# Expert routing with filler products on TensorE, a shorter chain on VectorE, eight row buffers, and 39 expert slots in place of 40

**Trace summary.** How to read it: one execution, slowest core, us unless ns; L and a number is a source line. 1 busy time by engine, 2 the same in 40 slices (tenths; PEclk the granted TensorE clock), 3 DMA queues, 4 the chain that set the end, 5 groups by cost and what they waited for, 6 DMA issues and landing times. The chain is left out here.

```text
span 996.9 us, 19647 instructions
## 1 busy us (share of the span) xinstructions
PE 875.0 (88%) x5265; PEld 300.6 (30%) x5266; DVE 773.6 (78%) x1134; ACT 636.1 (64%) x1213; POOL 153.3 (15%) x274
## 2 busy tenths in 40 slices
PE   4634799999999999999999999999998777727996
PEld 2310121212222222222212222222221366617996
DVE  6928799999999999999999999999990176653654
ACT  2230388888888888888888888888888411103443
POOL 4551000000000000000000000000000033332554
PEclk9775599999999999999999999999999767657998
DMA  4455141332414224142341423414233354226773
GB/s 116 173 161 185 51 121 48 105 88 77 130 50 111 85 77 122 51 118 75 86 116 49 127 70 92 110 48 134 62 89 123 113 174 139 77 85 205 220 211 88
DMA packets 61142, 108.65 MB, mean 109 GB/s; under 512 B 20027, under 2 KB 35774, under 8 KB 54993
## 3 DMA queue, kind: packets, MB, share of 16 engines
q1 hardware_dynamic: 51952, 90.88, 32.1%
q10 hardware_dynamic: 6336, 11.01, 3.7%
q0 software_dynamic: 2816, 6.32, 1.8%
HBM read 82.86 MB, written 25.84 MB: 109 GB/s over the span
## 5 line engine op out<-in xcount | busy, mean ns | idle before, releaser
L540 DVE TENSOR_REDUCE neg_max<-m_ps 128x1 f32<-128x1024 f32 x512 | 601.7, 1219 | 60.4 <-PE m_ps L602 59.0
L576 ACT ACTIVATE probs<-s_ps 128x512 f32<-128x512 f32 x1024 | 553.9, 598 | 138.1 <-PE s_ps L621 133.0
L621 PE MATMUL s_ps<-exp_q,exp_k 75*128 75x512 bf16 x1024 | 311.7, 386 | 3.6 <-ACT probs L576 3.6
L632 PE MATMUL o_ps<-probs,v_sb 128*9 128x512 f32 x2048 | 268.6, 596 | 0.9 <-ACT probs L576 0.7
L602 PE MATMUL m_ps<-max_k,max_q 56*128 56x512 bf16 x1024 | 171.4, 399 | 29.8 <-DVE neg_max L540 16.4
L621 PEld LDWEIGHTS s_ps<-exp_q,exp_k 75*128 75x128 bf16 x1024 | 60.3, 97 | 291.5 <-ACT probs L576 289.3
L515 POOL TENSOR_TENSOR neg_pieces<-neg_t,zero_row 128x32 bf16<-128x32 f32 x32 | 8.0, 251 | 632.9 <-DVE neg_t L546 632.9
L602 PEld LDWEIGHTS m_ps<-max_k,max_q 56*128 56x128 bf16 x1024 | 48.8, 93 | 180.6 <-issue 114.5
L632 PEld LDWEIGHTS o_ps<-probs,v_sb 128*9 128x9 f32 x2048 | 30.5, 88 | 106.4 <-ACT probs L576 89.7
L1165 DVE TENSOR_TENSOR pre<-h_ps,b_sb 128x512 f32<-128x512 f32 x40 | 27.7, 692 | 40.1 <-PE h_ps L1227 34.6
L1245 PE MATMUL y_ps<-w_sb,hid 128*128 x320 | 45.4, 285 | 2.0 <-ACT hid L1210 1.0
(11 more groups left out here) (115 smaller groups left out, 439.7 us busy)
## 6 DMA issues: line engine op xcount, KB each, us to landing
max_q<-q_parts SPq DMA_DIRECT2D x68, 192.0 KB
max_k<-k_parts SPq DMA_DIRECT2D x68, 192.0 KB
up<-w ACTq DMA_DIRECT2D x40, 256.0 KB, 3.1
exp_q<-q_parts SPq DMA_DIRECT2D x48, 192.0 KB
exp_k<-k_parts SPq DMA_DIRECT2D x48, 192.0 KB
ctx_raw<-ctx_sb SPq DMA_DIRECT2D x32, 256.0 KB, 3.2
raw<-ctx_raw SPq DMA_DIRECT2D x8, 1024.0 KB, 5.9
row_in<-sorted_rows SPq DMA_DIRECT2D x40, 128.5 KB, 2.9
```

The lines of the kernel that those rows point to most:

```text
L540: nc.vector.tensor_reduce(neg_max[:, hf, col:col + 1], m_ps[u % 2][:], mybir.AxisListType.XY, ALU.max, negate=True).then_inc(m_free, 1)
L576: nc.scalar.activation(probs[t % 2][:, j, :], s_ps[s_bank(par, n)][:], ACT.Exp, scale=QK_SCALE).then_inc(exp_done, 1)
L621: nc.tensor.matmul(s_ps[s_bank(par, n)][:], exp_k[par][0:SCORE_ROWS, j, kc * P:(kc + 1) * P], exp_q[par][0:SCORE_ROWS, j, hf * HALF:(hf + ...
L632: last = nc.tensor.matmul(o_ps[j * QUAD:j * QUAD + VW, :], v_sb[par][:, kc, j, :], probs[t % 2][:, j, :], start=(kc == 0), stop=(kc == TIL ...
```

**Starting point.**

- median of 3 runs: 999.35 us (998.83 to 1000.45)
- the profiled execution: 998.75 us, span 996.9 us
- PE busy: 875.0 us (88%)
- DVE busy: 773.6 us (78%)
- ACT busy: 636.1 us (64%)
- POOL busy: 153.3 us (15%)
- mean granted TensorE clock: 0.913 of full speed

**Reference program.**

```python
def _L0_ffn_ref(x, wr, br, w1, b1, w2, b2):
    scores = jnp.einsum('bsh,he->bse', x, wr) + br
    expert_id = jnp.argmax(scores, axis=-1)
    h = jnp.einsum('bsh,ehf->ebsf', x, w1) + b1[:, None, None, :]
    h = jax.nn.gelu(h, approximate=False)
    y = jnp.einsum('ebsf,efh->ebsh', h, w2) + b2[:, None, None, :]
    one_hot = jax.nn.one_hot(expert_id, E, dtype=x.dtype)
    out = jnp.einsum('ebsh,bse->bsh', y, one_hot)
    return out
x = L0_attn_x
x = x + _L0_attn_ref(_layernorm(x, axis=-1), L0_attn_Wq, L0_attn_Wk, L0_attn_Wv, L0_attn_Wo)
x = x + _L0_ffn_ref(_layernorm(x, axis=-1), L0_ffn_wr, L0_ffn_br, L0_ffn_w1, L0_ffn_b1, L0_ffn_w2, L0_ffn_b2)
```

**Change tried.**

- Expert slots: 39 in place of 40.
- TensorE: filler products `keep_warm(n)`, n bf16 products of 256 columns into a PSUM tensor that nobody reads: 6 after `transpose_rows`, 4 ahead of `rank_rows`, 24 at the end of each block, 8 and 100 around the final count. The router's bias and the start rows of the experts' ranges come in by one more product each.
- VectorE: the step with the bias, the addition of the start rows and the running f32 count with its cast go, and the Newton step of the norm has three operations in place of four.
- Each half has its own `rows` buffer (eight in place of two); the token numbers are copied into all of them at the start of the routing, and both `residual` and the sends use them. The transposed rows take the PSUM tensor of the transposed context, with waits that keep them apart.
- The loops of the routing are written out in Python on all engines.

```diff
 ROW = 2 * D + 1
-NSLOT = B * S // P + E
+NSLOT = B * S // P + E - 1
 BUFS = 8
...
-NORM_STEPS = 7
+NORM_STEPS = 6
...
     dve.reciprocal(rstd, tmp).then_inc(step, 1)
     dve.wait_ge(step, count + 3)
-    dve.tensor_tensor(tmp, rstd, rstd, ALU.mult).then_inc(step, 1)
+    dve.scalar_tensor_tensor(tmp, rstd, -0.5, rstd, ALU.mult, ALU.mult).then_inc(step, 1)
     dve.wait_ge(step, count + 4)
     dve.tensor_tensor(tmp, tmp, mv[:, :, 1], ALU.mult).then_inc(step, 1)
     dve.wait_ge(step, count + 5)
-    dve.tensor_scalar(tmp, tmp, -0.5, 1.5, ALU.mult, ALU.add).then_inc(step, 1)
+    dve.scalar_tensor_tensor(rstd, tmp, 1.5, rstd, ALU.add, ALU.mult).then_inc(step, 1)
     dve.wait_ge(step, count + 6)
-    dve.tensor_tensor(rstd, rstd, tmp, ALU.mult).then_inc(step, 1)
-    dve.wait_ge(step, count + 7)
...
-        rows = [sb(f"rows{p}", [P, BT, ROW]) for p in range(2)]
+        rows = [sb(f"rows{k}", [P, BT, ROW]) for k in range(2 * B)]
...
-        taken = sb("taken", [P, E])
+        slot_f = sb("slot_f", [P, BT])
+        plan_bf = sb("plan_bf", [P, E], BF16)
...
         a_ps = ps("a_ps", [P, HALF])
+        warm_ps = ps("warm_ps", [P, HALF])
         o_ps = ps("o3_ps", [P, BT, D])
-        n_ps = ps("n_ps", [P, HALF])
+        n_ps = a_ps
...
-        ROUTE_STEPS = 8
+        ROUTE_STEPS = 5
...
-            with pool.Fori(1, B) as b:
+            for b in range(1, B):
...
             nc.vector.tensor_copy(before_sb[:], before_f[:]).then_inc(consts, 1)
-            nc.vector.memset(taken[:], 0.0).then_inc(consts, 1)
+            nc.vector.tensor_scalar(plan_bf[:], plan_sb[:, 0:E], 1.0 / P, None, ALU.mult).then_inc(consts, 1)
             nc.vector.memset(taken_bf[:], 0.0).then_inc(consts, 1)
-            dve.wait_ge(consts, 3)
+            for k in range(NB):
+                nc.vector.tensor_copy(rows[k][:, :, 2 * D:ROW].bitcast(U32),
+                                      tokens_sb[:, BT * k:BT * (k + 1)].unsqueeze(2)).then_inc(consts, 1)
+            dve.wait_ge(consts, 3 + NB)
...
                 dve.wait_ge(o_ready, k + 1)
-                if not (isinstance(b, int) and b == 0):
-
-                    dve.wait_ge(sent[h], SENT * b)
-                nc.vector.tensor_tensor(rows[h][:, :, D:2 * D], o_ps[:], x_all[:, bass.ds(2 * BT * b + BT * h, BT), :],
+                nc.vector.tensor_tensor(rows[k][:, :, D:2 * D], o_ps[:], x_all[:, BT * k:BT * (k + 1), :],
                                         ALU.add).then_inc(res_ready, 1)
                 dve.wait_ge(res_ready, k + 1)
                 row_norms(nc.vector, norm_step, k * (NORM_STEPS + 1) + 1, var_ready, sqrt_done, k,
-                          rows[h][:, :, D:2 * D], stats, mv, rstd[:, :], norm_tmp[:, :], gate[:, :])
-                nc.vector.tensor_copy(rows[h][:, :, 2 * D:ROW].bitcast(U32), tokens_of(b, h))
+                          rows[k][:, :, D:2 * D], stats, mv, rstd[:, :], norm_tmp[:, :], gate[:, :])
                 for c in range(BT):
-                    nc.vector.tensor_scalar(rows[h][:, c, 0:D], rows[h][:, c, D:2 * D], mv[:, c, 0:1], rstd[:, c:c + 1],
+                    nc.vector.tensor_scalar(rows[k][:, c, 0:D], rows[k][:, c, D:2 * D], mv[:, c, 0:1], rstd[:, c:c + 1],
                                             ALU.subtract, ALU.mult).then_inc(xn_ready, 1)
-
-            def tokens_of(b, h):
...
                 dve.wait_ge(score_ready, k + 1)
-                nc.vector.tensor_tensor(score[:], score_ps, br_sb[:].unsqueeze(1).to_broadcast(wide), ALU.add).then_inc(route_step, 1)
+                nc.vector.tensor_reduce(best[:], score_ps, AX_X, ALU.max).then_inc(route_step, 1)
                 dve.wait_ge(route_step, s + 1)
+                nc.vector.tensor_tensor(score[:], score_ps, best[:].unsqueeze(2).to_broadcast(wide), ALU.is_equal).then_inc(route_step, 1)
+                dve.wait_ge(route_step, s + 2)
+                nc.vector.tensor_tensor(score[:], score[:], tie_sb[:].unsqueeze(1).to_broadcast(wide), ALU.mult).then_inc(route_step, 1)
+                dve.wait_ge(route_step, s + 3)
                 nc.vector.tensor_reduce(best[:], score[:], AX_X, ALU.max).then_inc(route_step, 1)
-                dve.wait_ge(route_step, s + 2)
-                nc.vector.tensor_tensor(score[:], score[:], best[:].unsqueeze(2).to_broadcast(wide), ALU.is_equal).then_inc(route_step, 1)
-                dve.wait_ge(route_step, s + 3)
-                nc.vector.tensor_tensor(score[:], score[:], tie_sb[:].unsqueeze(1).to_broadcast(wide), ALU.mult).then_inc(route_step, 1)
                 dve.wait_ge(route_step, s + 4)
-                nc.vector.tensor_reduce(best[:], score[:], AX_X, ALU.max).then_inc(route_step, 1)
-                dve.wait_ge(route_step, s + 5)
                 nc.vector.tensor_tensor(chosen[h][:], score[:], best[:].unsqueeze(2).to_broadcast(wide), ALU.is_equal).then_inc(chosen_ready, 1)
                 dve.wait_ge(chosen_ready, k + 1)
                 nc.vector.tensor_reduce(taken_add[:], chosen[h][:].rearrange("p c e -> p e c"), AX_X, ALU.add).then_inc(route_step, 1)
-                dve.wait_ge(route_step, s + 6)
-                nc.vector.tensor_tensor(taken[:], taken[:], taken_add[:], ALU.add).then_inc(route_step, 1)
                 dve.wait_ge(rank_ready, k + 1)
-                nc.vector.tensor_tensor(place[:], rank_ps, plan_sb[:, 0:E].unsqueeze(1).to_broadcast(wide), ALU.add).then_inc(route_step, 1)
-                dve.wait_ge(route_step, s + 8)
-                nc.vector.tensor_tensor(place[:], place[:], chosen[h][:], ALU.mult).then_inc(plan_step, 1)
-                dve.wait_ge(plan_step, 3 * k + 1)
-                nc.vector.tensor_copy(taken_bf[:], taken[:]).then_inc(plan_step, 1)
-                nc.vector.tensor_reduce(slot_f[:], place[:], AX_X, ALU.add).then_inc(plan_step, 1)
-                dve.wait_ge(plan_step, 3 * k + 3)
-                if not (isinstance(b, int) and b == 0):
+                nc.vector.tensor_tensor(place[:], rank_ps, chosen[h][:], ALU.mult).then_inc(plan_step, 1)
+                dve.wait_ge(route_step, s + 5)
+                nc.vector.tensor_tensor(taken_bf[:], taken_bf[:], taken_add[:], ALU.add).then_inc(plan_step, 1)
+                dve.wait_ge(plan_step, 2 * k + 2)
+                nc.vector.tensor_reduce(slot_f[:], place[:], AX_X, ALU.add).then_inc(slot_step, 1)
+                dve.wait_ge(slot_step, k + 1)
+                if b > 0:
                     dve.wait_ge(sent[h], SENT * b)
                 nc.vector.tensor_copy(slot[h][:], slot_f[:]).then_inc(slot_ready, 1)
...
-            with dve.Fori(1, B) as b:
+            for b in range(1, B):
...
                 pe.wait_ge(mixed_ready, k + 1)
+                if not (isinstance(b, int) and k == 0):
+
+                    pe.wait_ge(xn_copied, k)
...
+                pe.wait_ge(mixed_copied, k + 1)
                 for c in range(BT):
                     pe.wait_ge(xn_ready, BT * k + c + 1)
-                    last = nc.tensor.transpose(n_ps[:, c * P:(c + 1) * P], rows[h][:, c, 0:D], ident_sb[:])
+                    last = nc.tensor.transpose(n_ps[:, c * P:(c + 1) * P], rows[k][:, c, 0:D], ident_sb[:])
                 last.then_inc(xn_tp, 1)
...
                     pe.wait_ge(slot_ready, k)
+                nc.tensor.matmul(score_ps, before_f[0:1, 1, :], br_sb[0:1, :].unsqueeze(1).to_broadcast([1, BT, E]), start=True, stop=False)
                 for c in range(BT):
-                    last = nc.tensor.matmul(score_ps[:, c, :], xn_t[:, c * P:(c + 1) * P], wr_sb[:], start=True, stop=True)
+                    last = nc.tensor.matmul(score_ps[:, c, :], xn_t[:, c * P:(c + 1) * P], wr_sb[:], start=False, stop=(c == BT - 1))
                 last.then_inc(score_ready, 1)
...
                     nc.tensor.matmul(rank_ps[:, d:BT, :], before_sb[:, 1, :], chosen[h][:, 0:BT - d, :], start=False, stop=False)
+                nc.tensor.matmul(rank_ps, before_sb[:, 1, :], plan_bf[:].unsqueeze(1).to_broadcast([P, BT, E]), start=False, stop=False)
                 nc.tensor.matmul(rank_ps, before_sb[:, 1, :], taken_bf[:].unsqueeze(1).to_broadcast([P, BT, E]),
                                  start=False, stop=True).then_inc(rank_ready, 1)
-            pe.wait_ge(consts, 3)
+            pe.wait_ge(consts, 3 + NB)
+            warm = before_sb[:].rearrange("p a q -> p (a q)")
+
+            def keep_warm(n):
+
+                for _ in range(n):
+                    nc.tensor.matmul(warm_ps[:, 0:2 * P], before_sb[:, 1, :], warm, start=True, stop=True)
+
             def block_of(this, before, after):
                 transpose_rows(*before)
+                keep_warm(6)
                 score_rows(*before)
                 transpose_context(*this)
+                keep_warm(4)
                 rank_rows(*before)
                 times_wo(*this)
                 if after:
                     turn_heads(*after)
+                keep_warm(24)
             turn_heads(0, 0)
             transpose_context(0, 0)
             times_wo(0, 0)
```

(31 more changed lines are left out.)

**Effect.** The edit saved 1.5% of the run time.

The kernel after the change takes 985.8 us (median of 4 runs, 984.84 to 987.77), against 999.9 us before in the same comparison (4 runs, 998.83 to 1001.69). The ratio is 0.9848, with a 95% interval of 0.9831 to 0.9866: faster by 1.5%. The profiled execution took 985.52 us with a span of 983.7 us, 13.2 us under the span before. Its mean granted TensorE clock is 0.946 of full speed, against 0.913.

The account below looks back on a forecast made before the run. No engine is full in the routing; the chain from residual to Wo product sets each half's about 11.4 us. Terms -14 + 3 + 1.5 + 1 - 1.9 were summed to about -11 us: 988 us, range 980 to 996.

Parts of the forecast that it names:

- Continuous work holds the clock at full: TensorE in the routing: fillers should hold the clock at 1.00, as continuous work does in the expert layer.
- About 1.8 us a half, 14 us over eight: Routing halves: faster TensorE products and a shorter VectorE chain, less the bias product, save about 1.8 us each, 14 us over eight.
- The clock's part, put at 1.5 us: Each routing half at full clock: the eight 128x128 products save 1.0 us, the score product about 0.5.
- VectorE's chain loses 0.4 us, the bias product gives 0.1 or 0.2 back: Each routing half: one norm step and one choice step less save an estimated 0.4 us; the bias product costs 0.1 or 0.2.
- Written-out loops and eight row buffers are worth nothing: Routing: eight row buffers and written-out loops were put at nothing.
- 3 us lost while the first filled blocks still run at the low clock: First filled blocks of the routing: still at the low clock, where the fillers don't fit, costing 3 us.
- Token copies 1.5 us: Token copies, now ahead of everything: cost 1.5 us.
- The last 100 fillers may hold up the change of stage by 1 us: Change of stage: the last 100 fillers, 11 to 13 us at full clock, may delay it by 1 us or so.
- One slot less saves 1.93 us: Expert slots: one slot less saves its period, 1.93 us.
- The way to slower: Routing: clock stays low despite fillers, some 4 us more per half, last 100 take 21 us: about 1030 us; slower 0.09.

**Why the prediction was right, and which of its terms were off.**

The forecast was 988 us with a range of 980 to 996, and 985.8 us was measured. The main cause of the gain is the one named: the filler products hold TensorE's granted clock at 1.00 through the routing, where it had been 0.5 to 0.84. This shortens two f32 products that stand in the chain of every half (512 of the 4096 tokens; the routing does eight halves, one after the other): the product with Wo, on whose end VectorE's residual waits, and the score product of the rows with the router, on whose end the choice of the expert waits. From the start of the Wo product to the residual it was 2.26 us before and 1.18 after, from the start of the score product to the choice 1.45 and 1.10, as means of seven halves. Both ways of isolating the fillers agree. Put alone into the kernel before, they gave 992.93 us, a ratio of 0.9914 (0.9895 to 0.9932) to the kernel before; taken out of the changed kernel, they left 995.97 us, a ratio of 0.9951 (0.9926 to 0.9975). So the fillers are worth 8 us by the first and 10 us by the second.

- **Continuous work holds the clock at full.** Right in this kernel. Ten microseconds of routing had TensorE busy for 7.4 us at 0.67 before, and for 9.7 us at 1.00 after. The first half shows it best. In both kernels the clock had reached 1.00 by 800 us without any filler, while TensorE turned the heads of the context, and the first score product ran at full clock. From 800 to 802 and from 802 to 804 us the kernel before had TensorE busy for 1.10 and 1.82 us, and its Wo product behind them ran at half clock. The changed kernel had ten fillers there (0.82 and 0.60 us), TensorE was busy for 1.60 and 1.98 us, and its Wo product ran at full clock. Two lines of the kernel before, then two of the kernel after:

```profile
802.18 1.06 PE L1005 MATMUL r_ps<-wr_sb,xn_t 128*128 128x8 f32 x8 [0.68 <-ACT xn_t L945]
804.80 2.06 PE L988 MATMUL o_ps<-wo_sb,mixed_t 128*128 128x128 f32 x8
...
802.41 1.06 PE L1001 MATMUL r_ps<-wr_sb,xn_t 128*128 128x8 f32 x8
804.82 1.14 PE L982 MATMUL o_ps<-wo_sb,mixed_t 128*128 128x128 f32 x8
```

  The Trainium skill, "TensorE: Matmul & The Clock Gate", Part 1 on the clock gate, says that "the default state is throttled, and activity releases the throttle"; the trace agrees, with 0.50 in the changed kernel from 796 to 798 us, while TensorE was busy for the whole of it, 0.64 in the next 2 us and 1.00 from then on, already ahead of the first filler at 801.24.
- **About 1.8 us a half, 14 us over eight.** Nearly right: 11.16 to 9.49 us, 1.67 us in each of the seven measured halves, 11.6 us. The clock's part, put at 1.5 us, came to 1.08 + 0.35 = 1.43 us, or 10.0 us in seven. With the fillers alone in the kernel before, only 7.5 us arrived, because two small operations on VectorE then took 0.39 us in place of 0.17, in time with GpSimd's indirect DMAs: 0.44 us in each half of the loops.
- **VectorE's chain loses 0.4 us, the bias product gives 0.1 or 0.2 back.** The first came to 0.53 us, somewhat more; the second was put too low. The norm became 0.31 us shorter and the choice 0.22 us, but the bias product delays the score product by 0.33 us. The norm would have gained 0.12 us more, but in six of the eight halves of the changed kernel one of its operations took 0.29 us in place of 0.17, again in time with GpSimd's DMAs. With the fillers and written-out loops in both, the shorter chain, the token copies and the buffers took the halves only from 9.63 to 9.49 us, 1.0 us in seven.
- **Written-out loops and eight row buffers are worth nothing.** Wrong for the loops as long as the chain on VectorE is the long one. With fillers in the kernel before, writing out the loops took the halves from 10.08 to 9.63 us and the time from 992.93 to 988.43 us. With the shorter chain, loops and two row buffers together cost 1.6 us in seven halves, and 986.46 us was not told apart from 985.8. The step that failed is that durations of single operations were carried over from the old alignment of the engines. With the slow Wo product, a half's residual began 1.1 us after GpSimd had started to send the last half's rows (862.92 against 861.81), and the small operations of the norm took 0.17 us. With the fast one and the loops it began 0.10 us after (838.45 against 838.35), and two of them fell where GpSimd's DMAs delay them. With the loops written out it began 0.02 us ahead (844.66 against 844.68), and they took 0.17 us again. From the residual to the last row operation that is 5.26 us with loops and 4.73 us without: 0.44 us of delayed operations and some 0.1 us of gaps, where the loops compute addresses. Loops written out without fillers were not tried. The eight buffers were not tried by themselves either, but with the fillers, written-out loops and two buffers one residual waited for its buffer's rows to be sent, which with the delay that followed in the next half cost 0.5 us in seven halves (9.89 and 9.77 us where the others took 9.53 to 9.58).
- **3 us lost while the first filled blocks still run at the low clock.** Wrong for the profiled execution: the clock was full ahead of the first filler, as the lines above show, and it had been so at that place in the kernel before, whose first score product also took 1.06 us. The loss does occur: in the profile of the kernel without the last 100 fillers, one of the six profiles with fillers in the routing, the clock fell back to 0.50 during the first score product, although TensorE was busy for 1.98 of 2 us up to there and without a gap behind it, and the first two halves took 11.11 and 10.45 us instead of 9.51, some 2.5 us lost. So these fillers don't hold the clock in every execution; why it fell stays open.
- **Token copies 1.5 us.** Too much: from the start of the routing to the first residual 0.61 us came on top, and seven of the eight copies took 0.59 us in a row.
- **The last 100 fillers may hold up the change of stage by 1 us.** Left open. They take 11.7 us, and from the copied count to the expert layer 14.30 us passed, against 12.79 before. They end 2.75 us ahead of that start in the profile of the changed kernel, but 0.26 us ahead in the profile of the kernel before with the fillers alone. Without the 100 the kernel took 984.95 us, within the scatter (981.72 to 987.3); the two of its four executions with the higher mean clock, 0.941 and 0.942, took 983.34 and 981.72 us, which leaves room for a cost of 2 to 3 us. The fillers bring nothing that shows: the first up-products of the expert layer took 2.08 us each, at half clock, before and after.
- **One slot less saves 1.93 us.** Right as far as the profiles show: the expert layer took 97.2 to 98.8 us in the four profiles with 40 slots and 95.9 to 96.6 in the four with 39, 2.1 us between the means. In the time it was not seen: with 40 slots put back the median was 986.8 us, 1.0 us more, inside the scatter.
- **The way to slower**, fillers at a clock that stays low, 1030 us, did not occur: 24 of them took 2.78 us, and the copy of the transposed rows follows the last row operation by 0.42 us as before.

That the total came this near is in part luck. The terms as written add to 10.4 us less, not 11, and the span became 13.2 us shorter: less than forecast came from the halves (11.6 against 14 us), but the 3 us at the start were not lost.

**What to carry to other kernels.**

When a stage is a chain through several engines and TensorE is granted less than full clock in it, price the products in the chain at both levels; here the two steps that wait for f32 products were 3.7 of 11.2 us and lost 1.4. Look in the trace for where the clock is already full: there only the gaps behind it have to be filled. Products into an unread PSUM tensor win that back, provided they fit, at full clock, into gaps that TensorE has anyway. Fit them by the timeline: 24 products of 256 columns took 2.78 us here, and the transposes behind them began some 0.3 us later than they could have, which cost nothing because the last row operation came later still. Then look at the small operations on the other engines again: once one engine is faster, they stand differently to each other, and here a shift of some 0.1 us decided over 0.44 us in each period.

**What the runs showed of the hardware beyond what was expected.**

A `TENSOR_SCALAR` of 4 columns on VectorE, 0.17 us alone, took 0.28 to 0.40 us when it began 0.52 to 0.66 us after the start of an indirect DMA instruction on GpSimd, and then ended with that instruction, within 0.05 us (841.78 + 0.38 = 842.16 against 841.24 + 0.96 = 842.20). Beginning 0.41 us or less after it, or 0.75 us or more, the same operation took 0.17 or 0.18 us. The copy of four token numbers did the same (0.38 to 0.40 us at 0.54, in the kernel before; 0.17 at 0.83). Other operations of the same size did not: a `RECIPROCAL` or `TENSOR_TENSOR` that began 0.59 to 0.72 us after such a start kept its 0.16 to 0.18 us. In the changed kernel the last step of the norm is a `SCALAR_TENSOR_TENSOR`, which began 0.55 us after such a start and still took its 0.16 us:

```profile
845.44 0.96 POOL L797 DMA_INDIRECT sorted_rows<-rows,slot  x1 [0.30 <-issue]
846.08 0.29 DVE L170 TENSOR_SCALAR mv<-mv 128x4 f32<-128x4 f32 x1
...
846.70 0.96 POOL L797 DMA_INDIRECT sorted_rows<-rows,slot  x1 [0.30 <-issue]
847.25 0.16 DVE L179 SCALAR_TENSOR_TENSOR rstd<-norm_tmp,rstd 128x4 f32<-128x4 f32 x1
```

The Trainium skill, "SBUF — State Buffer", section "SBUF: two separate sides", calls the port pair that VectorE and GpSimd share an exclusive lock, held for the whole instruction of whichever starts first. By that rule an operation of VectorE that wants the pair waits for GpSimd's whole instruction; the trace agrees for a `TENSOR_SCALAR` that starts 0.52 to 0.66 us into it and not for one that starts in its first 0.41 us, which did not wait. That the port is the cause was not tried by itself.

Without fillers the same kernel ran from 991.08 to 1001.91 us in ten executions, with mean clocks of 0.924 to 0.906; with them, from 984.84 to 987.77 us in four.
